# Queries and keys in quadrants of 32 partitions, block-shaped query copies without a mask, maxima over two banks, a new order of work, and products of zeros in the attentions of both layers

## The chip, the cores and the metric

The kernel runs on the eight cores of one Trainium2 chip. Each core computes two of the sixteen sequences (numbered 0 and 1 below) with its own copy of all weights, and the cores do not talk to each other. The metric is the device time in microseconds (us) of one execution, taken on the slowest core. Shorter is better.

## The reference

Two transformer decoder layers run one after the other over `x` (16 sequences of 128 tokens, 128 features), both attending to a context `ctx` of the same shape. Cut to what matters:

```python
# layer 0: post-norm
x = layernorm(x + mha(x, x, x, sa_*))            # 16 heads of 8 features, biases
x = layernorm(x + mha(x, ctx, ctx, ca_*))
x = layernorm(x + moe(x))                        # 8 experts, ReLU, 128->512->128, top 2 of 8
# layer 1: pre-norm
xn = rmsnorm(x);  x = x + mha(xn, xn, xn, mask)  # scores where mask == 0 become -65504
xn = rmsnorm(x);  x = x + mha(xn, ctx, ctx, mask2)
xn = rmsnorm(x);  x = x + shared_expert(xn) + moe(xn)   # 8 + 1 experts, SiLU

def mha(xq, xk, xv, ...):
    q, k, v = xq @ wq + bq, xk @ wk + bk, xv @ wv + bv      # split into 16 heads of 8
    scores = einsum('bqhd,bkhd->bhqk', q, k) / sqrt(8)
    return einsum('bhqk,bkhd->bqhd', softmax(scores), v) @ wo + bo
```

So there are four attentions ("stages" 0 to 3: self and cross in layer 0, self and cross in layer 1) and two groups of experts, after stage 1 and after stage 3.

## The kernel before

**Pieces and their order.** The work is cut into named pieces, `name.sequence.stage...`. One string, `ORDER`, lists them all. Each engine's program walks that list (`pieces()`) and issues the pieces that are its own, so the string fixes the order of instructions on every engine, and semaphores do the rest: an engine whose next instruction waits holds everything behind it. Nothing is reordered at run time. The two sequences are interleaved by the list, as are the experts of one sequence with the attention of the other.

**One attention stage of one sequence** goes through these pieces:

- `kproj`, `qproj` (PE, lines 363 to 378): keys, values and queries, with features on partitions. Keys and queries come out doubled (`twice` in the host code): the 128 features are taken as two halves `a` of 64, and each half stands on partitions 0 to 63 and again on 64 to 127.
- `kh`, `ab` (ACT line 633 or 637, then DVE line 749 or 753): keys are split into a rounded part `KHM` and the rest, so that the two copies in `AB` hold a high and a low part.
- `ka` (DVE line 765) and `kc` (POOL line 1048): `A`, four copies of `AB`, each with a column of zeros and ones that leaves one head's 8 features.
- `qh`, `qf` (ACT lines 646, 650): rounded and full queries, times the scale 1/sqrt(8). `qa` (DVE line 780): `QA`, two masked copies of `QH`. `ql` (POOL lines 1056, 1060): the low part `QF - QH`, then two masked copies into `QB`. `kb` (POOL line 1069): a copy of half of `A` into `KB`, whose other half holds, from the start of the kernel, the rows that pick a head's maximum.
- `s1` (PE line 409, in stages 2 and 3 with a mask product, line 408): scores with queries on partitions, four heads to a bank of 512 columns, only to find each row's maximum: `mx` (DVE line 786), one reduction for each bank. `nm` negates the maxima, `nt` (PE line 433) turns them, and `sc` (ACT line 657) and `sd` (DVE line 810) copy them into rows 64 to 95 and 96 to 127 of `QB`.
- `s2` (PE lines 465 to 470): scores with keys on partitions, minus the maximum. `ex` (ACT line 666): the exponential of a bank. `av` (PE line 481): values times exponentials, with the sum in a ninth row. `ot0` (DVE), `ot1` (ACT), `tk` (PE line 493): out of PSUM and turned back, four transposes in one piece. `nr` (DVE lines 823 to 840): division by the sum.
- `hb`, `at`, `op` (PE, ACT, PE line 502): turned, copied, output projection. `rs` (DVE line 874): the residual is added out of PSUM, then moments (layer 0) or the sum of squares (layer 1). `pw` (POOL line 1087): the power of -1/2. `yn`, `fm`, `ns` (DVE, PE line 511, ACT line 683): the normed input of the next stage.

**Experts.** `h` (PE line 530) is four products of 128 columns in float32, `hr` (ACT line 702) ReLU or (line 707) tanh, `hs` (DVE line 971) the rest of SiLU, `y` (PE line 550) the second product, `ad` (DVE line 988) the sum. `j1`, `j2` norm between the layers. `masks` (DVE lines 910 to 926) turns the loaded masks into what the PE adds and into the floor of a row's maximum.

**Products of zeros.** `keep_clock` (line 348) issues products of a tile of zeros into a bank that is free. Before the change they stand only in layer 0, inside `s1`, `s2` and `fm`.

**PSUM.** Eight banks, four for each sequence: SC0, SC1, OB and TB.

## Time and profile before

| | |
|---|---|
| time, median of 3 runs | 161.45 us (160.71 to 161.5) |
| profiled execution, its own time | 160.65 us |
| its span on the slowest core (core 6) | 158.9 us |
| spans of the eight cores | 155.9 to 158.9 us |
| PE busy, LDWEIGHTS busy | 145.9 us (92%), 120.0 us (76%) |
| DVE busy | 104.5 us (66%) |
| ACT busy | 76.4 us (48%) |
| POOL busy | 48.6 us (31%) |
| chain that ended last | PE 79%, DVE 12%, issue 3%, DMA 2%, ACT 1% |

How to read it: the span runs from the first to the last instruction on the core, and the time of an execution is some 1.75 us more than the slowest span (160.65 - 158.9).
### The profile page before, as it was taken

Reading aid. Unit: us, or ns where it says so; the run is one execution under the profiler, and the core shown is the slowest. Engines: PE = TensorE matmul, PEld = TensorE weight load, DVE = VectorE, ACT = ScalarE, POOL = GpSimd, SP = SyncE. Lnnn points to the kernel's source line nnn. Section 1 sums busy time; section 2 is a strip of 40 time slices with the busy share of each in tenths; the row PEclk is TensorE's granted clock in tenths of the full one; section 3 lists DMA queues with packets and bytes.
Section 4 is the critical chain, followed back from the end, with each engine's and each line's share of the span. In section 5 each row is a group of like instructions: output and inputs, shape, how many; then the busy total and the mean of one; then the engine's idle time right before and its main releaser. Section 6 shows DMA issues by size and latency. Waiting matters only on the chain.

```text
span 158.9 us, 3414 instructions; the slowest of 8 cores (155.9 to 158.9 us)
## 1 busy us (share of the span) xinstructions
PE 145.9 (92%) x1218; PEld 120.0 (76%) x1218; DVE 104.5 (66%) x320; ACT 76.4 (48%) x209; POOL 48.6 (31%) x94
## 2 busy tenths in 40 slices
PE   6997799979999999999999939999689999999993
PEld 1954566646578999999997717696458899999993
DVE  0459785695957542663776798684897764757563
ACT  3644356548355665648537503637408334424330
POOL 4575706839230030110902189201750010000000
PEclk9999999999999999999999995999999999999999
DMA  5999999899950000000000000000000000000001
GB/s 141 166 232 268 248 333 239 288 322 308 319 192 5 0 0 0 4 0 0 4 2 0 0 2 4 0 0 4 0 0 0 6 0 0 0 4 0 0 4 33
DMA packets 7088, 12.42 MB, mean 78 GB/s; under 512 B 920, under 2 KB 2080, under 8 KB 7072
## 3 DMA queue, kind: packets, MB, share of 16 engines
q1 hardware_dynamic: 6784, 12.13, 27.1%
q8 instruction: 10, 0.16, 0.4%
q10 hardware_dynamic: 288, 0.08, 0.2%
q14 instruction: 6, 0.05, 0.1%
HBM read 12.07 MB, written 0.13 MB: 77 GB/s over the span
## 4 chain that ended last, share of the span: by engine, by line
PE 79%; DVE 12%; issue 3%; DMA 2%; ACT 1%
PE SC L530 20%; PE TB L550 10%; PE OB L550 9%; DVE MX L786 6%; PE SC L468 5%; PE SC L470 4%; PE OB L481 3%; PE TB L378 3%; PE SC L409 3%; PE SC L465 3%; PE SC L363 2%; DMA XF<-x_feat 2%; PE TB L493 2%; PE TB L348 2%; PE SC L348 2%
## 5 line engine op out<-in xcount | busy, mean ns | idle before, releaser
L1087 POOL TENSOR_TENSOR RD<-RE,EXPN 128x1 f32<-128x1 f32 x12 | 6.6, 550 | 61.3 <-DVE RE L857 34.9
L666 ACT ACTIVATE PT<-SC 128x512 f32<-128x512 f32 x32 | 18.7, 597 | 12.8 <-PE SC L470 12.3
L702 ACT ACTIVATE HT<-SC,CV 128x128 f32<-128x128 f32 x64 | 18.1, 368 | 10.7 <-PE SC L530 7.2
L468 PE MATMUL SC<-QA,A 128*128 128x256 f32 x64 | 21.1, 354 | 2.2 <-ACT QB L657 1.0
L786 DVE TENSOR_REDUCE MX<-SC 128x4 f32<-128x512 f32 x24 | 16.1, 686 | 4.1 <-PE SC L409 3.7
L530 PE MATMUL SC<-XT,W1b 128*128 128x128 f32 x144 | 18.2, 276 | 0.1
L530 PEld LDWEIGHTS SC<-XT,W1b 128*128 128x128 f32 x144 | 17.1, 192 | 0.5 <-issue 0.5
L707 ACT ACTIVATE HT<-SC 128x512 f32<-128x512 f32 x18 | 10.5, 597 | 14.3 <-PE TB L550 7.2
L971 DVE SCALAR_TENSOR_TENSOR HT<-HT,SC 128x512 f32<-128x512 f32 x18 | 12.2, 684 | 7.7 <-ACT HT L707 7.5
L530 PE MATMUL SC<-XT,W1a 128*128 128x128 f32 x128 | 16.9, 278 | 0.0
L470 PE MATMUL SC<-QB,KB 128*128 128x256 f32 x64 | 16.6, 283 | 0.0
L468 PEld LDWEIGHTS SC<-QA,A 128*128 128x128 f32 x64 | 12.5, 195 | 4.5 <-issue 2.0
L530 PEld LDWEIGHTS SC<-XT,W1a 128*128 128x128 f32 x128 | 15.4, 192 | 0.6 <-issue 0.2
L1048 POOL TENSOR_SCALAR A<-AB,CV 128x256 fp32r<-128x256 f32 x24 | 11.7, 502 | 10.9 <-DVE AB L753 10.0
L470 PEld LDWEIGHTS SC<-QB,KB 128*128 128x128 f32 x64 | 12.4, 193 | 0.5
L409 PE MATMUL SC<-A,QA 128*128 128x512 f32 x24 | 12.1, 539 | 0.7 <-DVE MX L786 0.3
L780 DVE TENSOR_SCALAR QA<-QH,CV 128x256 fp32r<-128x256 f32 x16 | 9.3, 619 | 3.4 <-ACT QH L646 3.0
L550 PE MATMUL TB<-W2b,HT 128*128 128x128 f32 x80 | 10.6, 277 | 0.0
L550 PEld LDWEIGHTS TB<-W2b,HT 128*128 128x128 f32 x80 | 9.6, 192 | 0.2 <-issue 0.2
L683 ACT ACTIVATE XT<-OB,CV 128x128 f32<-128x128 f32 x10 | 4.0, 405 | 11.3 <-PE OB L511 11.2
L657 ACT ACTIVATE QB<-TB 32x128 fp32r<-32x128 f32 x16 | 4.3, 268 | 10.0 <-PE TB L433 9.5
L988 DVE SCALAR_TENSOR_TENSOR X<-OB,G,X 128x128 f32<-128x128 f32 x16 | 5.5, 349 | 5.4 <-PE OB L550 4.8
(149 smaller groups left out, 300.8 us busy)
## 6 DMA issues: line engine op xcount, KB each, us to landing
W1b<-w SPq DMA_DIRECT2D x9, 256.0 KB, 6.9
W2b<-w SPq DMA_DIRECT2D x9, 256.0 KB, 9.6
W1a<-w SPq DMA_DIRECT2D x8, 256.0 KB, 7.9
W2a<-w SPq DMA_DIRECT2D x8, 256.0 KB, 9.2
WA<-att_w SPq DMA_DIRECT2D x3, 384.0 KB, 10.7
RV<-rows SPq DMA_DIRECT2D x1, 548.0 KB, 8.7
MI<-masks SPq DMA_DIRECT2D x1, 512.0 KB, 10.6
WA<-att_w SPq DMA_DIRECT2D x2, 192.0 KB, 3.3
```

What stands on the lines that cost most here:

```text
L409: pe.matmul(o[:], QA[b][:, a, j, :], A[b][:, a], start=st < 2, stop=True, skip_group_check=True).then_inc(s1[b], 1)
L468: pe.matmul(half, A[b][:, a, 2 * c2 + cc, :], QA[b][:, a], start=st < 2, stop=False, skip_group_check=True)
L470: i = pe.matmul(half, KB[b][:, a, 2 * c2 + cc, :], QB[b][:, a], start=False, stop=True, skip_group_check=True)
L530: i = pe.matmul(SC[x % 2][b][:, c * S:(c + 1) * S], W1[l][:, e, c * 128:(c + 1) * 128], XT[(1, 4)[l]][b][:], start=True, stop=True)
L550: i = pe.matmul(y_bank(b, x), HT[x % 2][b][:, c, :], W2[l][:, e, c, :], start=c == 0, stop=c == HC - 1, skip_group_check=True)
L666: act.activation(PT[b][:, u, :], s2_bank(b, u)[:], ACT.Exp).then_inc(ex[b], 1)
L702: i = act.activation(HT[x % 2][b][:, c, :], SC[x % 2][b][:, c * S:(c + 1) * S], ACT.Relu, bias=B1[:, e, c:c + 1])
L707: act.activation(HT[x % 2][b][:].rearrange("p c t -> p (c t)"), SC[x % 2][b][:], ACT.Tanh, scale=0.5).then_inc(th[b], 1)
L780: i = dve.tensor_scalar(QA[b][:, :, j, :], QH[b][:], col(QM + j), None, ALU.mult)
L786: dve.tensor_reduce(MX[b][:, a, j, :], s1_bank(b, g)[:].rearrange("p (c k) -> p c k", c=CS), AX.X, ALU.max).then_inc(mx[b], 1)
L971: dve.scalar_tensor_tensor(HT[x % 2][b][:].rearrange("p c t -> p (c t)"), HT[x % 2][b][:].rearrange("p c t -> p (c t)"), 1.0, SC[x % 2][b] ...
L1048: i = pool.tensor_scalar(A[b][:, :, c, :], AB[b][:], col(CM + c), 1.0, ALU.mult, ALU.mult)
```

## The change

It does the following.

- **Quadrants.** `twice` now lays out quarters of 32 features: partitions 0 to 31 hold a quarter's high part and 32 to 63 its low part, and 64 to 127 the same for the next quarter. Queries of odd and even `j` then lie in different halves of the partitions, so `QA` is zero outside its half. The zeros are set once at the start, and ACT writes the queries straight into place (`queries_hi`, two activations for each half of the partitions in stages 0 and 1, one in 2 and 3). `QH`, `QL` and DVE's `qa` are gone. The low part is one subtraction for each half, on 32 partitions (`queries_lo`).
- **KB** is made from `AB` by a scale and a bias for each partition: on POOL (`keys_again`), two parts in stages 0 and 2, four in 1 and 3, and the other two parts of stages 0 and 2 on ACT (`keys_shift_rows`, piece `kx`). The copies of the picking rows at the start are gone.
- **Maxima.** PSUM is one tile of four banks for each sequence, and `row_max` takes two banks in one reduction. The fourth `s1` waits for the first of these.
- **Copies of maxima.** `sd` moves from DVE to ACT.
- **Scale.** 1/sqrt(8) goes into the exponential; ACT's four preparing activations are gone.
- **Turning back** is cut in two pieces (`tk0`, `tk1`).
- **Residual.** In layer 0 the PE adds it (`ri`, a product of `X` with the identity, onto which `op` adds); DVE takes its moments straight from PSUM.
- **Norms.** The sum of squares takes in the epsilon through a 129th column; the norm between the layers has two joined operations in place of a standardisation, a product and a sum.
- **Products of zeros** are pieces of their own, `w0` to `w3`, and `w1` (before `s1`) and `w3` (before the norm's transpose) now stand in layer 1 too, two products each.
- **Order.** The whole string is new: both sequences start together, and the masks are prepared in stage 1 and no more among the experts.

```diff
 ORDER = """
-kproj.0.0 qproj.0.0 kh.0.0 qproj.1.0 kproj.1.0 qh.0.0 ab.0.0 qf.0.0 va.0.0 kc.0.0 qa.0.0 qh.1.0
...
+sc.1.0.1 ex.0.0.3 av.0.0.2 s2.1.0.1 ex.1.0.0 av.0.0.3 ri.0.0 ot1.0.0 s2.1.0.2 ex.1.0.1 tk1.0.0
+av.1.0.0 nr.0.0 ex.1.0.2 s2.1.0.3 av.1.0.1 ex.1.0.3 hb.0.0 kproj.0.1 ot0.1.0 at.0.0 av.1.0.2
...
-        X = each("X", [128, D])
+        XE = each("X", [128, D + 1])
+        X = [t[:, 0:D] for t in XE]
...
+        P = [ctx.enter_context(nc.psum_tensor(f"P_{b}", [128, 4 * 512], F32)) for b in range(NB)]
+        def banks(i):
+            return [P[b][:, 512 * i:512 * (i + 1)] for b in range(NB)]
+        OB, SC, TB = banks(0), [banks(1), banks(2)], banks(3)
...
-            def keep_clock(bank, n):
+            def keep_clock(b, k, st=0):
+                if k == 0:
+                    bank = OB[b]
+                elif k == 1:
+                    pe.wait_ge(ab[b], st + 1)
+                    bank = SC[0][b]
+                elif k == 2:
+                    pe.wait_ge(mx[b], 2 * st + 1)
+                    bank = SC[1][b]
+                else:
+                    pe.wait_ge(an[b], st + 1)
+                    bank = TB[b]
+                n = (4, 3 if st < 2 else 2, 2, 3 if st < 2 else 2)[k]
                 for _ in range(n):
                     pe.matmul(bank[:], WARM[:, 0, :], WARM[:].broadcast_to((128, 4, D)), start=True,
                               stop=True, skip_group_check=True)
...
                     pe.wait_ge(va[b], st + 1)
                     if st == 2:
...
+                    if st % 2 == 0:
+                        pe.wait_ge(kx[b], st // 2 + 1)
+                    pe.wait_ge(ql[b], 2 * st + 2)
                 if c2 == 0:
...
+            def residual_in(b, st):
+                pe.wait_ge(ot0[b], st + 1)
+                if st == 0:
+                    pe.wait_ge(x0, 1)
+                else:
+                    pe.wait_ge(xg[b], 1)
+                pe.matmul(OB[b][:, D:2 * D], ID, X[b][:], start=True, stop=False,
+                          skip_group_check=True)
...
             def out_proj(b, st):
                 pe.wait_ge(at_[b], st + 1)
-                pe.matmul(OB[b][:, D:2 * D], AT[b][:], WA[st][:, OW_:OW_ + D], start=True, stop=True)\
-                    .then_inc(op[b], 1)
+                pe.matmul(OB[b][:, D:2 * D], AT[b][:], WA[st][:, OW_:OW_ + D], start=st >= 2,
+                          stop=True, skip_group_check=True).then_inc(op[b], 1)
...
+            def queries_hi(b, st):
+                act.wait_ge(qp[b], st + 1)
+                for j in range(JS):
+                    rows = slice(HALF * j, HALF * (j + 1))
+                    if st < 2:
+                        for a in range(2):
+                            n = query_bias(st, a)
+                            i = act.activation(QA[b][rows, a, j, :], TB[b][rows, a * S:(a + 1) * S],
+                                               ACT.Identity, bias=CV[rows, n:n + 1])
+                    else:
+                        i = act.activation(QA[b][rows, :, j, :], TB[b][rows, 0:2 * S]
+                                           .rearrange("p (a t) -> p a t", a=2), ACT.Copy)
+                i.then_inc(qh[b], 1)
...
+            def keys_shift_rows(b, st):
+                act.wait_ge(ab[b], st + 1)
+                for c in range(2, CS):
+                    i = act.activation(KB[b][:, :, c, :], AB[b][:], ACT.Identity, scale=col(HM + c),
+                                       bias=col(SM + c))
+                i.then_inc(kx[b], 1)
...
-            def row_max(b, st, g):
-                a, j = divmod(g, JS)
-                dve.wait_ge(s1[b], 4 * st + g + 1)
-                dve.tensor_reduce(MX[b][:, a, j, :], s1_bank(b, g)[:].rearrange("p (c k) -> p c k", c=CS),
+            def row_max(b, st, a):
+                dve.wait_ge(s1[b], 4 * st + 2 * a + 2)
+                src = P[b][:, 512 * (1 - a):512 * (3 - a)]
+                dve.tensor_reduce(MX[b][:, a, :], src.rearrange("p (h k) -> p h k", h=JS * CS),
                                   AX.X, ALU.max).then_inc(mx[b], 1)
...
+                                      dst.bitcast(F32), NEG / SCALE, 8.0 / SCALE, ALU.add, ALU.min)\
                         .then_inc(ca[b], 1)
-            def shift_copy(b, st, a):
-                dve.wait_ge(nt[b], 2 * st + a + 1)
-                dve.tensor_copy(QB[b][96:128, a, 1, :], TB[b][96:128, 256 + a * S:256 + (a + 1) * S])\
-                    .then_inc(sd[b], 1)
...
-                                         accum_out=SS[b][:]).then_inc(ln[b], 1)
-                dve.wait_ge(ln[b], k + 1)
-                dve.tensor_scalar(RE[b][:], SS[b][:], D * EPS, None, ALU.add).then_inc(re[b], 1)
+                dve.scalar_tensor_tensor(SQ[b][:], XE[b][:], 1.0, XE[b][:], ALU.mult, ALU.mult,
+                                         accum_out=RE[b][:]).then_inc(re[b], 1)
...
-                dve.tensor_tensor(dst[:], OB[b][:, D:2 * D], X[b][:], ALU.add).then_inc(ln[b], 1)
                 if st < 2:
-                    dve.wait_ge(ln[b], k + 1)
-                    moments(b, dst[:], k + 1)
-                else:
+                    moments(b, OB[b][:, D:2 * D], k)
+                else:
+                    dve.tensor_tensor(X[b][:], OB[b][:, D:2 * D], X[b][:], ALU.add)\
+                        .then_inc(ln[b], 1)
...
             def junction_moments(b):
+                k = norm_base(2)
                 dve.wait_ge(acc[b], NE)
-                moments(b, X[b][:], norm_base(2))
+                moments(b, X[b][:], k)
+                dve.scalar_tensor_tensor(YG[b][:], X[b][:], MV[b][:, 0:1], row("n3_g"),
+                                         ALU.subtract, ALU.mult).then_inc(ln[b], 1)
             def junction_squares(b):
                 k = norm_base(2)
-                standard(b, YG[b][:], X[b][:], 2).then_inc(ln[b], 1)
+                dve.wait_ge(rd[b], 3)
                 dve.wait_ge(ln[b], k + 3)
-                dve.tensor_tensor(RR[b][:], YG[b][:], row("n3_g"), ALU.mult).then_inc(ln[b], 1)
-                dve.wait_ge(ln[b], k + 4)
-                dve.tensor_tensor(X[b][:], RR[b][:], row("n3_b"), ALU.add).then_inc(ln[b], 1)
-                squares(b, k + 5)
+                dve.scalar_tensor_tensor(X[b][:], YG[b][:], RD[b][:, 0:1], row("n3_b"),
+                                         ALU.mult, ALU.add).then_inc(ln[b], 1)
+                squares(b, k + 4)
...
             def normal(b, i):
                 if i < 2:
-                    standard(b, YN[b][:], RR[b][:], i).then_inc(yn[b], 1)
+                    standard(b, YN[b][:], OB[b][:, D:2 * D], i).then_inc(yn[b], 1)
                 else:
...
-                                   ALU.subtract).then_inc(qm[b], 1)
-                pool.wait_ge(qm[b], st + 1)
                 for j in range(JS):
-                    i = pool.tensor_scalar(QB[b][0:HALF, :, j, :], QL[b][:],
-                                           CV[0:HALF, QM + j:QM + j + 1], 1.0, ALU.mult, ALU.mult)
-                i.then_inc(ql[b], 1)
+                    rows = slice(HALF * j, HALF * j + 32)
+                    pool.tensor_tensor(QB[b][rows, :, j, :], QF[b][rows],
+                                       QA[b][rows, :, j, :].bitcast(F32), ALU.subtract)\
+                        .then_inc(ql[b], 1)
+                    pool.wait_ge(ql[b], 2 * st + j + 1)
             def keys_again(b, st):
-                if st % 2 == 0:
-                    pool.wait_ge(ka[b], st // 2 + 1)
-                pool.wait_ge(kc[b], st + 1)
-                pool.tensor_scalar(KB[b][0:HALF].rearrange("p a c t -> p (a c t)"),
-                                   A[b][0:HALF].rearrange("p a c t -> p (a c t)"), 1.0, 1.0,
-                                   ALU.mult, ALU.mult).then_inc(kb[b], 1)
+                pool.wait_ge(ab[b], st + 1)
+                for c in range(CS if st % 2 else 2):
+                    i = pool.tensor_scalar(KB[b][:, :, c, :], AB[b][:], col(HM + c), col(SM + c),
+                                           ALU.mult, ALU.add)
+                i.then_inc(kb[b], 1)
...
             pool.memset(EXPN[:], -0.5).then_inc(c_one, 1)
             for b in range(NB):
...
                 pool.memset(NM[b][:].bitcast(F32), 0.0)
...
-            pool.tensor_copy(KB[1][HALF:], shift_picks()).then_inc(c_one, 1)
-            pool.wait_ge(c_one, 3)
```

What the order does on ACT at the start. Before (`QH` and `QF` are the queries, `KHM` the keys, `QB<-TB` the copy of maxima, `PT` an exponential; `_0` and `_1` are the sequences):

```order
L633 ACTIVATE KHM_0<-SC0_0,CB,CV 128x128 x2
L646 ACTIVATE QH_0<-TB_0,CB 128x128 x2
L646 ACTIVATE QF_0<-TB_0,CB 128x128 x2
L646 ACTIVATE QH_1<-TB_1,CB 128x128 x2
L646 ACTIVATE QF_1<-TB_1,CB 128x128 x2
L633 ACTIVATE KHM_1<-SC0_1,CB,CV 128x128 x2
L657 ACTIVATE QB_0<-TB_0 32x128
L623 ACTIVATE IDB<-CV 128x128
L666 ACTIVATE PT_0<-SC1_0 128x512
L657 ACTIVATE QB_0<-TB_0 32x128
```

And now (`QA` is the block-shaped query copy, `KB` the keys' second tile, `P` the PSUM tile):

```order
L632 ACTIVATE KHM_0<-P_0,CV 128x128 x2
L632 ACTIVATE KHM_1<-P_1,CV 128x128 x2
L622 ACTIVATE IDB<-CV 128x128
L648 ACTIVATE QA_0<-P_0,CV 64x128 x4
L671 ACTIVATE KB_0<-AB_0,CV 128x2x128 x2
L671 ACTIVATE KB_1<-AB_1,CV 128x2x128 x2
L660 ACTIVATE QF_0<-P_0,CV 128x128 x2
L648 ACTIVATE QA_1<-P_1,CV 64x128 x4
L660 ACTIVATE QF_1<-P_1,CV 128x128 x2
L678 ACTIVATE QB_0<-P_0 32x128
L688 ACTIVATE QB_0<-P_0 32x128
L693 ACTIVATE PT_0<-P_0 128x512 x2
```

Sequence 1's keys now stand ahead of sequence 0's queries, four `KB` copies and sequence 1's queries stand ahead of sequence 0's first copy of maxima.

What it does on DVE in stage 1 of sequence 0. Before, from the first maxima of that stage:

```order
L786 TENSOR_REDUCE MX_0<-SC0_0 128x4
L786 TENSOR_REDUCE MX_0<-SC1_0 128x4
L786 TENSOR_REDUCE MX_0<-OB_0 128x4
L794 TENSOR_SCALAR NM_0<-MX_0 128x2x4
L874 TENSOR_TENSOR RR_1<-OB_1,X_1 128x128
L853 BN_STATS BN_1<-RR_1 128x6
L855 BN_AGGR MV_1<-BN_1 128x2
L857 TENSOR_SCALAR RE_1<-MV_1 128x1
L810 CAST QB_0<-TB_0 32x128
L786 TENSOR_REDUCE MX_0<-SC0_0 128x4
L862 TENSOR_SCALAR YN_1<-RR_1,MV_1,RD_1 128x128
L794 TENSOR_SCALAR NM_0<-MX_0 128x2x4
```

And now, over the same work (`MZ`, `MA` and `MF` are made from the masks `MI`):

```order
L811 TENSOR_REDUCE MX_0<-P_0 128x8
L880 TENSOR_SCALAR YN_1<-P_1,MV_1,RD_1 128x128
L820 TENSOR_SCALAR NM_0<-MX_0 128x2x4
L811 TENSOR_REDUCE MX_0<-P_0 128x8
L925 TENSOR_SCALAR MZ<-MI 128x256 x2
L926 TENSOR_SCALAR MA<-MI 128x1024
L933 TENSOR_REDUCE MF<-MA 128x2 x2
L937 TENSOR_SCALAR MF<-MF 128x4
L938 TENSOR_SCALAR MF<-MF 128x4
L941 TENSOR_TENSOR MF<-MF 128x4
L820 TENSOR_SCALAR NM_0<-MX_0 128x2x4
```

The mask block stands between sequence 0's last maxima of the stage and their negation; the additions `RR` and the copies into `QB` are gone.

What it does on DVE in layer 1, from the maxima of stage 2 of sequence 1 back to the keys before them. Before:

```order
L753 TENSOR_TENSOR AB_1<-SC0_1,KHM_1 128x256
L765 TENSOR_SCALAR A_1<-AB_1,CV 128x2x128 x2
L780 TENSOR_SCALAR QA_1<-QH_1,CV 128x2x128 x2
L775 COPY VA0_1<-SC1_1 128x16x8
L874 TENSOR_TENSOR X_0<-OB_0,X_0 128x128
L846 SCALAR_TENSOR_TENSOR SQ_0,SS_0<-X_0 128x128
L849 TENSOR_SCALAR RE_0<-SS_0 128x1
L786 TENSOR_REDUCE MX_1<-SC0_1 128x4
```

And now:

```order
L796 TENSOR_SCALAR A_1<-AB_1,CV 128x2x128 x2
L806 COPY VA1_0<-P_0 128x16x8
L784 TENSOR_TENSOR AB_0<-P_0,KHM_0 128x256
L890 TENSOR_TENSOR X_0<-P_0,X_0 128x128
L866 SCALAR_TENSOR_TENSOR SQ_0,RE_0<-X_0 128x129
L811 TENSOR_REDUCE MX_1<-P_1 128x8
```

The masked copies `QA_1` are gone, and the values copy stands ahead of this piece of the list.

## Rows read from the trace of the kernel before

**Rows 1.** Spans and granted TensorE clock of single cores

```profile
core 0: 158.0 us, clock 0.968
...
core 6: 158.9 us, clock 0.989
core 7: 155.9 us, clock 1.000
```

**Rows 2.** Busy us by stretch; then PEclk, DMA share, GB/s

```profile
core 6: us, PE busy (x) PEld busy (x) DVE busy (x) ACT busy (x) POOL busy (x), PEclk, DMA share, GB/s
10.65:47.20 36.55, 32.42 (x275) 21.62 (x273) 27.53 (x74) 18.17 (x45) 19.23 (x36) 1.00 0.95 283
47.20:83.10 35.90, 35.90 (x314) 33.85 (x313) 20.86 (x81) 21.77 (x78) 6.40 (x11) 1.00 0.01 3
83.10:117.90 34.80, 29.95 (x248) 21.43 (x248) 26.79 (x80) 15.68 (x39) 15.68 (x27) 0.95 0.00 1
117.90:156.50 38.60, 38.54 (x356) 37.22 (x356) 25.45 (x78) 14.90 (x30) 0.55 (x2) 1.00 0.01 1
90.00:95.00 5.00, 2.54 (x17) 1.65 (x16) 4.77 (x14) 1.39 (x5) 3.67 (x6) 1.00 0.00 2
95.00:100.00 5.00, 4.98 (x22) 3.85 (x23) 4.17 (x11) 2.15 (x6) 4.81 (x9) 0.66 0.02 3
```

**Rows 3.** Products of zeros (line 348): PE and PEld busy, PEclk, by stretch

```profile
10.65:47.20 36.55, 7.65 (x28) 2.31 (x26) 1.00 0.95 283
83.10:117.90 34.80, 0.00 (x0) 0.00 (x0) 0.95 0.00 1
```

**Rows 4.** Masked query copies (line 780): DVE busy, PEclk, DMA share, GB/s, by stretch

```profile
10.65:47.20 36.55, 3.97 (x6) 1.00 0.95 283
83.10:117.90 34.80, 3.62 (x6) 0.95 0.00 1
```

**Rows 5.** Page, costliest groups: form, count | busy, mean ns | idle before

```profile
L666 ACT ACTIVATE PT<-SC 128x512 f32<-128x512 f32 x32 | 18.7, 597 | 12.8 <-PE SC L470 12.3
...
L786 DVE TENSOR_REDUCE MX<-SC 128x4 f32<-128x512 f32 x24 | 16.1, 686 | 4.1 <-PE SC L409 3.7
...
L780 DVE TENSOR_SCALAR QA<-QH,CV 128x256 fp32r<-128x256 f32 x16 | 9.3, 619 | 3.4 <-ACT QH L646 3.0
...
L657 ACT ACTIVATE QB<-TB 32x128 fp32r<-32x128 f32 x16 | 4.3, 268 | 10.0 <-PE TB L433 9.5
```

**Rows 6.** Groups kept apart by form, same columns

```profile
L810 DVE CAST QB<-TB 32x128 fp32r<-32x128 f32 x16 | 4.7, 297 | 2.8 <-PE TB L433 2.4
...
L816 DVE COPY OT<-OB 128x256 f32<-128x256 f32 x8 | 3.4, 423 | 2.5 <-PE OB L481 2.4
...
L775 DVE COPY VA<-SC 128x128 f32<-128x128 f32 x8 | 2.2, 278 | 0.0
...
L637 ACT ACTIVATE KHM<-SC,CV 128x256 fp32r<-128x256 f32 x4 | 1.9, 477 | 0.9 <-PE SC L363 0.9
```

**Rows 7.** Timeline of DVE: both sequences' first moments

```profile
24.50 0.29 DVE L853 BATCH_NORM_STATS2 BN<-RR 128x6 f32<-128x128 f32 x1
...
32.93 0.29 DVE L853 BATCH_NORM_STATS2 BN<-RR 128x6 f32<-128x128 f32 x1
```

**Rows 8.** Timeline of DVE: first and last instruction of the mask block

```profile
50.26 0.49 DVE L910 TENSOR_SCALAR MZ<-MI 128x256 f32<-128x256 int32 x2
...
52.44 0.17 DVE L926 TENSOR_TENSOR MF<-MF 128x4 f32<-128x4 f32 x1
```

**Rows 9.** Timeline of ACT: start, length, what

```profile
6.81 0.62 ACT L646 ACTIVATE QH<-TB,CB 128x128 fp32r<-128x128 f32 x2 [0.36 <-PE TB L378]
```

**Rows 10.** Chain that ended last, 8 to 20 us: start, length, what

```profile
8.90 1.45 PE OB L348 x4
10.36 0.65 PE SC L348 x3
11.00 0.25 PE SC L409
...
13.40 0.31 DVE QB L810
...
18.70 0.48 PE SC L409
```

**Rows 11.** Tile MI, core 6: issue of its transfer and time to landing

```profile
L330 SPq DMA_DIRECT2D MI<-masks x1: 768/768/768, 21.0 to 21.0; - x1
...
DMA to landing us min/median/max: 10.6/10.6/10.6
```

**Rows 12.** Tile MI, core 7: the same

```profile
L330 SPq DMA_DIRECT2D MI<-masks x1: 1054/1054/1054, 22.4 to 22.4; - x1
...
DMA to landing us min/median/max: 11.7/11.7/11.7
```

**Rows 13.** Timeline of DVE, 98 to 118 us

```profile
98.33 1.30 DVE L780 TENSOR_SCALAR QA<-QH,CV 128x256 fp32r<-128x256 f32 x2 [0.25 <-ACT QH L650]
...
113.35 1.50 DVE L780 TENSOR_SCALAR QA<-QH,CV 128x256 fp32r<-128x256 f32 x2
114.77 0.27 DVE L874 TENSOR_TENSOR X<-OB,X 128x128 f32<-128x128 f32 x1
...
116.23 0.74 DVE L903 TENSOR_SCALAR YN<-X,RD 128x128 f32<-128x128 f32 x1
```

293 lines of the change are left out of this document (132 added, 161 removed).

## The prediction

> **What bounds the kernel now.** I read the spans of all cores first [rows 1]. The fastest and the slowest lie 3.0 us apart; the slowest, core 6, ran at a mean clock of 0.989, so the clock matters by about a microsecond and no more. Then I cut core 6's span where the kind of work changes [rows 2]. From 47.2 to 83.1 us (experts of layer 0) and from 117.9 to 156.5 us (experts of layer 1) PE is never idle, 35.90 of 35.90 and 38.54 of 38.60 us: nothing that leaves another engine shortens these 74.5 us, and every product added there costs its length. In the two attention stretches it is otherwise. From 10.65 to 47.2 us PE stands idle 4.1 of 36.55 us, and 7.65 us more are products of zeros [rows 3], fill for waiting. From 83.1 to 117.9 us it stands idle 4.85 of 34.80 us, with no fill, and the clock's mean is 0.95; the five microseconds from 95 to 100 ran at a mean of 0.66 (part of them at 1.2 GHz), behind the five in which PE was idlest (2.54 busy). That cost at most 0.34 x 5 = 1.7 us. What PE waits for is DVE: it is busy 27.53 of 36.55 us and 26.79 of 34.80 us (75 and 77%), ACT 18.17 and 15.68 us (50 and 45%), POOL 53 and 45% [rows 2]. Each sequence is one long chain, both need DVE in turn, and a finished product often waits until DVE is free. So the gain is to be had in the two attention stretches, 71 us in all, by what leaves DVE, as long as ACT does not take its place.
>
> **The change part by part, layer 0's attention (10.65 to 47.2 us).** From DVE go:
> - the masked query copies, 3.97 us in six instructions [rows 4]. Their mean over the kernel is 619 ns [rows 5];
> - the copies of odd maxima, eight of 297 ns: 2.4 us [rows 6];
> - three residual additions of some 0.29 us. The nearest row with a length is the first moments, 0.29 us [rows 7]: 0.9 us;
> - half the maxima's starts. Sixteen reductions of 512 columns take 686 ns each [rows 5]. DVE's copies out of PSUM take 278 ns for 128 and 423 ns for 256 columns [rows 6], 1.13 ns a column, so 512 more columns are 580 ns: my estimate for 1024 is 1.27 us, and eight of them save 0.8 us. Bounds: nothing saved (1.37 us each), or half (0.69).
>
> To DVE comes the mask block, which stood among the experts, where nobody waited for it: 50.26 to 52.61 us, 2.35 us [rows 8]. PE gets four residual products in layer 0, which it can issue while it waits for the exponentials: nothing, or 0.9 us if all four (at most 0.22 us each, as long as a product of 512 zeros [rows 10]) fall on the path. DVE ends at 27.5 - 3.97 - 2.4 - 0.9 - 0.8 + 2.35 = 21.8 us.
>
> To ACT come the copies of odd maxima, eight of 0.27 us (2.2 us, the same form as line 657's [rows 5]); the extra pair of query activations, a pair being 0.62 us [rows 9], in three stages of the four: 1.9 us; and four scaled copies of keys. Of these the trace has no instance from SBUF; the nearest are line 637's of the same size, 474 ns [rows 6], bounds 0.27 us (the smallest activation) and 0.60 us (an exponential of twice the size [rows 5]). I take 0.5: 2.0 us. ACT ends at 18.2 + 6.1 = 24.3 us. So the busiest engine beside PE falls from 27.5 to 24.3 us. If only that difference comes out, the stretch is 3.2 us shorter; if waiting shrinks in proportion (36.55 / 27.53 = 1.33), 4.3 us.
>
> A walk along the chain gives where it comes from. The projections end at 8.90 us [rows 10], now with sequence 0's queries last. ACT then does what the new order lists: sequence 0's queries (1.25 us), four key copies (2.0), 0.62, sequence 1's queries 1.25, 0.62, two copies of maxima 0.54. It ends at 15.2 to 15.3 us, while before the second copy ended at 13.7 [rows 10]: sequence 0 is 1.6 us **later**. But sequence 1's queries are ready at 14 us, and its first scores stood at 18.70 us [rows 10]: it is some 4.5 us **earlier**. Before, sequence 0's first moments stood at 24.50 and sequence 1's at 32.93 us [rows 7]; I expect some 24.6 and 28. In stage 1 both run closely together; sequence 0's chain loses the addition, waits behind sequence 1's masked copies and half of the transposes, and gains the mask block of 2.35 us right behind its last maxima, of which its first two exponentials (1.2 us) hide half. Its first expert, at 47.2 us before, I expect at 43.6 us. I take **-3.6 us**, between the two values above.
>
> **The masks' landing** could add to it. Their transfer is issued at 21.0 us and lands 10.6 us later, at 31.6 us; on core 7 it is 22.4 + 11.7 = 34.1 us [rows 11, 12]. By the walk DVE comes to them at about 33 us. Cost 0 to 1.1 us on the core where it lands last, and that is the core with the shortest span [rows 1]: I take 0, and 1 for the bound.
>
> **Layer 1's attention (83.1 to 117.9 us).** From DVE go 3.62 us of masked copies [rows 4], 2.4 us of copies, about 0.8 us of maxima and 1.2 us by the shorter norms (four additions or scalings of up to 0.29 us, by the same row as above): 26.8 falls to 18.8 us. ACT rises from 15.7 to some 20.5 us (2.2 and 2.0 us as above, and one more query activation in each of three). Four of these masked copies stood on a chain by themselves: 1.30 us at 98.33 between sequence 0's queries and its scores, and 1.50 us at 113.35, behind which stood sequence 0's residual (114.77) and norm (116.23, itself 0.74 us) before its first expert [rows 13]. In their place comes 0.3 us of ACT: about 1 us each. PE is now next: even if it never idled and never slowed, the stretch would be 34.8 - 4.85 - 1.7 = 28.25 us, plus what is added to it. Added are two products of zeros at six places in this stretch, twelve of 0.216 us (0.65 us for three [rows 10]): 2.6 us, so no less than 30.9 us. Where such a product falls into idle time it costs nothing. The gain lies between 0.0 (they all fall on the path and the rest is only reshuffled) and 3.9 us. By the chain it is 2 us of masked copies, 0.7 of norms, 0.5 of turning back in halves, 1.0 of the slow clock, less 1.2 us, nearly half of the twelve products, for those that do not fall into a gap: **-3.0 us**.
>
> Not all masked copies are equal: their mean is 619 ns [rows 5], the pair at 113.35 took 750 each while POOL worked on keys and low queries, and the norm at 116.23 took 0.74 us beside the same [rows 13]. The Trainium skill (SBUF — State Buffer, section Who interferes with whom) says that a DVE instruction of this kind and a POOL instruction exclude each other for their whole length. That speaks against the change: POOL's work does not shrink, so by the rule a part of the waiting passes to the norm and to `ka`. Put at a third of the 2 us, the sum would be 0.7 us higher; the rows alone do not ask for that.
>
> **The expert stretches.** PE is full there, and each stretch gets one pair of products of zeros, 0.43 us: **+0.9 us**. That the fourth score product now waits for a whole reduction of two banks, and two score products come before the first, I put at nothing: before, the pair of reductions stood ahead of the negation too. If DVE idles meanwhile it costs 0.5 us a stage.
>
> **Weighed against it.** A product of zeros waits for its own condition (keys, maxima or the division), and in PE's row everything of the other sequence stands behind it. The Trainium skill says so in general (TensorE: Matmul & The Clock Gate, section The mechanism: products start and end in program order, only weight loads overlap). In layer 0 such products were there before and took 7.65 us [rows 3] in a stretch with 4.1 us idle. If by that order half of the twelve in layer 1 are not hidden but all twelve are paid, my sum is 1.4 us higher, 157.1 us, still in the forecast.
>
> **Sum.** -3.6 - 3.0 + 0.9 = -5.7 us on a span of 158.9 us: 153.2 us. The profiled execution took 160.65 us, so it would be 155.0. It lay 0.8 us under the median of the runs (161.45), so the median would be **155.7 us**.
>
> **The rivals.**
> 1. *ACT takes DVE's place (slower).* It is the only engine with more work, at 66% in layer 0, and a fixed row puts key copies and the other sequence's queries ahead of the copies of maxima. For it: the 1.6 us of the walk at the start. Against: before, ACT idled ahead of exponentials for 12.8 us [rows 5]. Price: 1.6 us in each of the four stages, +6.4, and masks +2.3 in full, less four masked pairs of 1 us on the chain, +0.9 for PE: +5.6 us, 167.0 us. It decides from 1.7 us a stage on, where it has eaten the 6.6 us.
> 2. *Only layer 0 gains.* Layer 1's stretch stays at its length because PE fills it with the twelve products: -3.6 + 0.9 and the masks' 1.0 late: 159.7 us; with half of layer 1's, 158.3.
> 3. *Both holes close.* With DVE at 60% the sequences no longer queue for it: layer 0 by 5.5 us (all idle time, 4.1, and 1.4 us of fill), layer 1 by 3.9 and the expert stretches unchanged but for 0.9: 161.45 - 8.5 = 152.9, and 151 if the fill of layer 0 goes further.
> 4. *The masks hold DVE.* If stage 1 comes to them at 31 us, the latest core waits 3 us and everything of both sequences with it: 158.7 us.
>
> **How the numbers follow.** The forecast has 0.45 (154 to 157.5 us), the third rival 0.22, the second 0.15, the fourth 0.05, the first 0.13. The range leaves out the first rival nearly whole and the far end of the third: 151.3 to 160.3 us. Half a per cent, 0.8 us, is what a measurement of this kernel can tell from no change. Faster by more: the forecast, the third, the fourth and two thirds of the second, 0.82; within it 0.05; slower 0.13.
>
> **What would show it.** Right: sequence 0's first moments at 24 to 25.5 us and sequence 1's near 28; the first expert product at 43 to 44.5 us; DVE under 22 us and ACT near 24 in the stretch before; a reduction of two banks near 1.27 us; no clock under 1.00 in layer 1's attention; some 32 us from the end of layer 0's last expert to layer 1's first, before 34.8. Wrong: ACT busy without a break while PE waits for copies of maxima; DVE waiting for the transfer of the masks; products of zeros in the chain that ended last in layer 1; a key copy on ACT over 0.6 us.

## The result, and the profile after

The changed kernel takes 164.95 us (median of 4 runs, 164.65 to 165.55), the kernel before 161.08 us beside it; the ratio is 1.027 with a 95% interval of 1.018 to 1.035. Run again later it was 1.027 (1.022 to 1.033). It is slower by 2.7%, and the forecast of 155.7 us, its range included, was wrong.

The spans of all cores lie at 160.6 to 162.8 us, where [rows 1] had 155.9 to 158.9:

```profile
core 0: 161.3 us, clock 1.000
...
core 4: 162.8 us, clock 1.000
```

The clock, which [rows 1] gave as 0.968 for core 0, is now 1.000 there. On core 4, the slowest: first the very window of [rows 2], then four stretches cut at this kernel's own marks (its first product of scores, its first expert product, the end of layer 0's last one, layer 1's first):

```profile
10.65:47.20 36.55, 33.20 (x276) 21.42 (x273) 20.96 (x48) 25.23 (x67) 20.77 (x39) 1.00 0.93 275
11.63:50.61 38.98, 35.06 (x301) 22.57 (x299) 22.56 (x54) 25.69 (x68) 21.25 (x39) 1.00 0.85 251
50.61:85.73 35.12, 35.12 (x296) 33.71 (x295) 16.72 (x63) 22.53 (x79) 6.24 (x11) 1.00 0.01 2
85.73:123.23 37.50, 33.75 (x280) 22.31 (x280) 22.20 (x62) 20.87 (x53) 17.39 (x31) 1.00 0.00 1
123.23:160.25 37.02, 37.01 (x339) 35.55 (x337) 22.65 (x68) 13.77 (x29) 0.55 (x1) 1.00 0.01 2
```

Beside [rows 2] the reader is to see that the loads moved the way that was forecast and the lengths did not. DVE's busy time in layer 0's attention fell from 27.53 to 22.56 us and ACT's rose from 18.17 to 25.69; in layer 1's attention DVE fell from 26.79 to 22.20 (less than forecast: 18.8), ACT rose to 20.87 (20.5), and the clock is 1.00 where it was 0.95. Yet the first stretch is 38.98 us long and the third 37.50, against 36.55 and 34.80. The same form of row for the groups that were estimated:

```profile
L811 DVE TENSOR_REDUCE MX<-P 128x8 f32<-128x1024 f32 x16 | 19.5, 1221 | 8.6 <-PE P L410 8.3
```

```profile
L671 ACT ACTIVATE KB<-AB,CV 128x256 fp32r<-128x256 f32 x8 | 4.3, 591 | 0.1
```

A maximum over two banks takes 1221 ns (my estimate was 1.27 us), a key copy on ACT 591 ns over both layers and 0.52 us for the first four (0.5). The chain that ended last:

```profile
PE 86%; DVE 5%; ACT 3%; issue 2%; DMA 2%
PE P L532 19%; PE P L552 19%; PE P L356 7%; PE P L474 6%; PE P L461 5%; PE P L410 4%; PE P L463 4%; DVE MX L811 4%; PE P L371 3%; PE P L386 3%; PE P L458 3%; PE P L488 3%; DMA XF<-x_feat 2%; PE P L409 2%; PE P L434 2%
```

PE stands for 86% of it, 79% before; DVE fell from 12 to 5%. The products of zeros (L356) are 7%.

For all later comparisons I cut each core's timeline at the same five marks and took the mean of the eight cores. Where two orders put the first expert product at another place among the attention's last pieces, only the sum of a layer's two stretches compares. "First scores" is when the first product of scores starts; it varies from execution to execution (8.6 to 9.4 us among the kernels that share the old start), so a few tenths there mean nothing. The ratios are of whole executions, each against the kernel before run beside it, and go by the slowest core; the columns are means of cores of one execution, so the two need not agree to the tenth.

| kernel | first scores | L0 attention | L0 experts | L0 sum | L1 attention | L1 experts | L1 sum | ratio to before, 95% interval |
|---|---|---|---|---|---|---|---|---|
| before | 9.0 | 36.7 | 36.1 | 72.8 | 34.5 | 38.6 | 73.1 | 1 |
| after | 10.0 | 39.8 | 35.1 | 74.9 | 37.5 | 37.0 | 74.5 | 1.027 (1.018-1.035) |
| after_again | 10.1 | 39.8 | 35.1 | 74.9 | 37.5 | 37.0 | 74.5 | 1.027 (1.022-1.033) |
| no_l1_zeros | 10.1 | 40.1 | 34.7 | 74.8 | 38.1 | 36.8 | 74.9 | 1.031 (1.026-1.035) |
| no_zeros | 10.3 | 40.5 | 34.5 | 75.0 | 37.6 | 36.8 | 74.4 | 1.028 (1.022-1.034) |
| masks_late | 9.6 | 39.9 | 36.4 | 76.3 | 37.5 | 37.0 | 74.5 | 1.033 (1.029-1.036) |
| old_order | 9.1 | 40.1 | 36.8 | 76.9 | 35.9 | 40.1 | 76.0 | 1.039 (1.036-1.041) |
| before_two_bank | 9.4 | 40.2 | 36.1 | 76.4 | 36.7 | 38.5 | 75.1 | 1.031 (1.028-1.034) |
| old_order_chain | 8.9 | 37.5 | 36.8 | 74.2 | 33.1 | 38.5 | 71.6 | 0.995 (0.993-0.997) |
| after_one_bank | 9.8 | 39.9 | 35.1 | 75.0 | 36.8 | 37.0 | 73.9 | 1.025 (1.020-1.029) |
| after_chain | 10.4 | 40.0 | 35.1 | 75.1 | 37.8 | 37.0 | 74.8 | 1.028 (1.025-1.031) |
| after_start | 9.8 | 38.8 | 35.1 | 73.9 | 37.5 | 37.0 | 74.5 | 1.013 (1.009-1.017) |
| best_dve | 8.6 | 37.5 | 36.8 | 74.3 | 33.6 | 38.5 | 72.1 | 0.999 (0.997-1.002) |
| old0_new1 | 8.5 | 37.2 | 37.5 | 74.6 | 38.4 | 36.8 | 75.2 | 1.022 (1.016-1.028) |
| new0_old1 | 8.5 | 41.0 | 37.7 | 78.7 | 33.4 | 38.5 | 71.9 | 1.024 (1.018-1.030) |
| after_unlock | 9.1 | 43.6 | 35.1 | 78.8 | 37.5 | 37.0 | 74.5 | 1.052 (1.047-1.056) |
| res_dve | 8.8 | 37.5 | 36.6 | 74.1 | 33.2 | 38.5 | 71.7 | 0.996 (0.993-0.999) |
| res_dve_zeros | 9.4 | 37.4 | 35.9 | 73.3 | 33.4 | 38.5 | 71.9 | 0.993 (0.990-0.996) |

Between before and after the loss sits in three places: 1.0 us ahead of the first scores, 2.1 us in layer 0, 1.4 us in layer 1. Two runs are not in this table, before_sd_act (ratio 1.001, 0.997 to 1.004) and best_pool (1.004, 1.001 to 1.007): in their profiled execution some cores ran longer at a lower clock than in the others, so only their times are used.

### The profile page after: what moved, and what is told of

It reads as the page before. It is cut to its first block, busy times and chain, and to the rows that moved or that the text cites. A ratio compares the mean times of both kernels' runs of the same rounds, so it can differ in the third digit from the quotient of the medians.

```text
span 162.8 us, 3442 instructions; the slowest of 8 cores (160.6 to 162.8 us)
## 1 busy us (share of the span) xinstructions
PE 151.1 (93%) x1242; PEld 120.4 (74%) x1242; DVE 87.8 (54%) x259; ACT 88.6 (54%) x241; POOL 51.5 (32%) x105
## 4 chain that ended last, share of the span: by engine, by line
PE 86%; DVE 5%; ACT 3%; issue 2%; DMA 2%
PE P L532 19%; PE P L552 19%; PE P L356 7%; PE P L474 6%; PE P L461 5%; PE P L410 4%; PE P L463 4%; DVE MX L811 4%; PE P L371 3%; PE P L386 3%; PE P L458 3%; PE P L488 3%; DMA XF<-x_feat 2%; PE P L409 2%; PE P L434 2%
## 5 line engine op out<-in xcount | busy, mean ns | idle before, releaser
L693 ACT ACTIVATE PT<-P 128x512 f32<-128x512 f32 x32 | 18.9, 598 | 11.5 <-PE P L463 10.8
L1097 POOL TENSOR_TENSOR RD<-RE,EXPN 128x1 f32<-128x1 f32 x12 | 6.7, 554 | 57.5 <-DVE RE L875 39.2
L730 ACT ACTIVATE HT<-P,CV 128x128 f32<-128x128 f32 x64 | 18.2, 371 | 11.3 <-PE P L552 7.8
L811 DVE TENSOR_REDUCE MX<-P 128x8 f32<-128x1024 f32 x16 | 19.5, 1221 | 8.6 <-PE P L410 8.3
L461 PE MATMUL P<-QA,A 128*128 128x256 f32 x64 | 20.4, 343 | 0.3 <-issue 0.3
L532 PE MATMUL P<-XT,W1b 128*128 128x128 f32 x144 | 18.9, 277 | 0.0
L552 PE MATMUL P<-W2b,HT 128*128 128x128 f32 x144 | 18.4, 275 | 0.0
L532 PEld LDWEIGHTS P<-XT,W1b 128*128 128x128 f32 x144 | 17.4, 192 | 0.4 <-issue 0.2
L552 PEld LDWEIGHTS P<-W2b,HT 128*128 128x128 f32 x144 | 17.2, 192 | 0.0
L532 PE MATMUL P<-XT,W1a 128*128 128x128 f32 x128 | 16.9, 276 | 0.0
L552 PE MATMUL P<-W2a,HT 128*128 128x128 f32 x128 | 16.9, 277 | 0.0
L552 PEld LDWEIGHTS P<-W2a,HT 128*128 128x128 f32 x128 | 15.7, 192 | 0.5
L532 PEld LDWEIGHTS P<-XT,W1a 128*128 128x128 f32 x128 | 15.7, 192 | 0.4
L356 PE MATMUL P<-WARM 128*128 128x512 bf16 x52 | 15.0, 398 | 0.0
```

The costliest lines, as they stand in the source:

```text
L356: pe.matmul(bank[:], WARM[:, 0, :], WARM[:].broadcast_to((128, 4, D)), start=True, stop=True, skip_group_check=True)
L461: pe.matmul(half, A[b][:, a, 2 * c2 + cc, :], QA[b][:, a], start=st < 2, stop=False, skip_group_check=True)
L532: i = pe.matmul(SC[x % 2][b][:, c * S:(c + 1) * S], W1[l][:, e, c * 128:(c + 1) * 128], XT[(1, 4)[l]][b][:], start=True, stop=True)
L552: i = pe.matmul(y_bank(b, x), HT[x % 2][b][:, c, :], W2[l][:, e, c, :], start=c == 0, stop=c == HC - 1, skip_group_check=True)
L693: act.activation(PT[b][:, u, :], s2_bank(b, u)[:], ACT.Exp, scale=SCALE).then_inc(ex[b], 1)
L730: i = act.activation(HT[x % 2][b][:, c, :], SC[x % 2][b][:, c * S:(c + 1) * S], ACT.Relu, bias=B1[:, e, c:c + 1])
```

## The experiments

**Products of zeros and the mask block: three runs that cleared the first suspects.** The edits are in the order alone:

```diff
 no_l1_zeros:  - w1.0.2 w1.1.2 w1.0.3 w3.0.2 w1.1.3 w3.1.2 w3.0.3 w3.1.3
 no_zeros:     - the same, and w1, w2, w3 of stages 0 and 1
 masks_late:   - masks.0 (behind sd.0.1.0)   + masks.0 (behind gates.0.0)
```

> The changed kernel without the 16 products of zeros in layer 1 (w1 and w3 of stages 2 and 3); layer 0 keeps its own. Theory Z (the added products cost their time on TensorE's queue): 16 x 0.216 = 3.5 us at most, of which about 12 stand in the attention hole, so the time falls by 2 to 3.5 us, from 165.0 to about 162, and the hole from the first scores of stage 2 to layer 1's first expert shrinks from 37.5 to about 35 us. Theory O (the new order of the work itself costs, the products fall into waits): the time stays within 0.8 us of 165.0, and the hole with it. Theory C (the products keep the clock): without them the clock falls in the hole as before, and the time does not fall or rises by up to 1 us.

> The changed kernel without any product of zeros in the attentions of both layers (w1 to w3, 42 products); the ten ahead of the first scores stay. If every product cost its 0.216 us on the chain, 42 x 0.216 = 9.1 us fall away less what the clock takes: Theory Z: 158 to 161. Theory O with the clock: in layer 0 the granted clock falls below 0.9 in some slices between 12 and 47 us and the time is 163 to 167, no better than with layer 0's products.

> The changed kernel with the mask block (2.9 us of VectorE) put back behind the gates of sequence 0, among layer 0's experts, where the kernel before had it. Theory M (the block stands on the chain in stage 1 of layer 0): sequence 0's shift in stage 1 comes 2.9 us sooner, the first expert comes 1.5 to 2.9 us sooner than 50.75 us, and the time falls by about 2, to 163. Theory O (TensorE's order holds the stage for other reasons, the block lies beside that): the first expert moves by less than 0.5 us and the time by less than 0.6.

Measured: 1.031, 1.028 and 1.033, none better than the changed kernel. Of the theories, Z is refuted twice: without layer 1's 16 products its attention is 0.6 us *longer*, not 2.5 shorter, and without all of them (48; the expectation miscounts them as 42) the first stretch is 0.7 us longer. Theory C came true (its time rose by 1.1 us, just over the 1 us that it named), and core by core its two sides come apart. Here is layer 1's attention in no_l1_zeros on core 0 and on core 6:

```profile
83.32:121.99 38.67, 32.88 (x269) 22.45 (x268) 22.19 (x62) 20.83 (x53) 17.33 (x31) 0.96 0.00 1
```

```profile
84.57:121.81 37.24, 31.44 (x268) 21.41 (x268) 22.21 (x62) 20.86 (x53) 17.38 (x31) 1.00 0.00 1
```

Three of its cores kept the clock at 1.00 and take 37.2 us; five fell to 0.96 and take 38.4 to 38.7. With the products all eight stay at 1.00 and take 37.5. So the twelve of this stretch cost 0.27 us, and save a core that would lose its clock 0.9 to 1.2. The four products among the experts cost 0.43 us in layer 0 and 0.21 in layer 1 (35.12 against 34.69, 37.01 against 36.80). For layer 0's attention, one window of core 6 of the changed kernel and of no_zeros, and between them the products of zeros alone (L356 of the changed kernel):

```profile
11.00:50.00 39.00, 34.97 (x299) 22.30 (x297) 22.71 (x54) 26.02 (x69) 21.51 (x40) 1.00 0.85 258
```

```profile
11.00:50.00 39.00, 6.95 (x26) 1.81 (x23) 1.00 0.85 258
```

```profile
11.00:50.00 39.00, 32.53 (x269) 21.28 (x269) 21.92 (x51) 25.87 (x68) 21.17 (x40) 0.91 0.87 261
```

The granted clock is 1.00 with the products and 0.91 without. 6.95 us of products went, yet TensorE's busy time fell by 2.44 us only: the other products took some 4.5 us longer at the lower clock. So 7% of the chain, as the page put it, was no net price. How much of it is waiting that stays, and how much a price that the lost clock takes back, these runs don't separate in layer 0, since none of the eight cores kept its clock there without the products. A share of the chain tells who was busy on it, not what would go away. M is refuted as well: with the block among the experts layer 0's attention stays at 39.9 us (39.8), and the block's place among the experts costs 1.2 us there. That left theory O.

**The operations without the order.**

```diff
 old_order: the changed kernel, its ORDER replaced by the one before, with
-qa.b.st   mx.b.st.0 .. .3   tk.b.st
+          mx.b.st.0 .1 (where .1 and .3 stood)   tk0.b.st tk1.b.st
+ri.b.st ahead of hb.b.st, kx.b.st ahead of kb.b.st, w0 to w3 where the zeros stood
```

> The changed kernel's operations (mask-free copies of the queries on ScalarE, two-bank maxima, quadrants, key copies with a bias, residual through TensorE, norms with one operation less) in the order of the kernel before, with layer 0's products of zeros where the kernel before had them and none in layer 1, and the mask block among the experts. Theory O (the order is what costs): 157 to 160, below the kernel before's 161.1, since the operations take 6 to 8 us from VectorE in each attention. Theory S (the operations themselves cost, through ScalarE's longer list and through scores that wait for two banks): 162 to 165, and the attention holes are as long as in the changed kernel (36 us to the first expert).

Measured 167.3 us, ratio 1.039: slower than the changed kernel. O is refuted for this pair, and S is right in kind but named 162 to 165 us: the changed operations cost 3.9% in the old order, and the new order took some of that back. So the operations were taken one by one.

**The step that was mis-sized.**

```diff
 before_two_bank (the kernel before; PSUM is one tile of four banks a sequence, as the reduction needs)
-for g in 0..3: reduce MX[a, j] <- s1_bank(g), 128x512    # four an attention
+for a in 0..1: reduce MX[a]    <- P[two banks], 128x1024 # two
-scores1 g == 3: pe.wait_ge(mx[b], 4 * st + 1)
+scores1 g == 3: pe.wait_ge(mx[b], 2 * st + 1)
 (the negation, the second scores and the first product with the values wait on the new count likewise)
```

> The kernel before with one edit: each half's two one-bank maxima become one two-bank maximum, which waits for both products of scores; the fourth product of scores waits for the whole of it. Theory L (the length of the chain counts: a shift waits 1.22 us of reduction after the second product in place of some 0.65): each half of each attention gets 0.5 us longer, 16 halves, of which a half to three quarters stand alone on the chain: + 3 to 6 us, 164 to 167. Theory V (VectorE's load counts): 16 x 0.1 us less work, the time stays within 1 us of 161.2.

> The kernel before with one edit: the odd copy of the shift (32 x 128) goes from VectorE to ScalarE, behind the even one. Theory L: the two copies no longer run side by side, + 0.27 us for each of 16 halves: up to 4.3 us, some 1.5 to 3 of them on the chain, 162.5 to 164. Theory V: 16 x 0.30 us leave VectorE, the time falls by 0.5 to 1.5 us, or stays.

Measured: 166.2 us, ratio 1.031: the two-bank maxima alone make the kernel before 5.0 us slower, 3.5 us in layer 0's attention and 2.2 in layer 1's, nothing in the expert stretches. It is not the clock: its five cores at 1.00 in layer 0's attention take 39.7 to 40.1 us there, the seven such cores of the kernel before 36.2 to 37.0. Theory L holds, V is refuted, although V's premise is true. The page of before_two_bank:

```profile
PE 147.1 (90%) x1218; PEld 120.9 (74%) x1218; DVE 103.7 (63%) x304; ACT 76.5 (47%) x209; POOL 48.6 (30%) x94
```

DVE's busy time is 103.7 us, and was 104.5; the kernel got slower with less work on it. before_sd_act, with the odd copy on ScalarE, is 1.001: neither theory's 1.5 us; the copy moves for nothing.

Why a maximum over two banks costs that much stands in the timeline. First the kernel before, core 6, at sequence 1's first scores (start, length, engine, line):

```profile
18.70 0.70 PE L409 MATMUL SC<-A,QA 128*128 128x512 f32 x2 [0.21 <-DVE QA L780]
...
19.20 0.69 DVE L786 TENSOR_REDUCE MX<-SC 128x4 f32<-128x512 f32 x1 [0.76 <-PE SC L409]
...
20.14 0.68 DVE L786 TENSOR_REDUCE MX<-SC 128x4 f32<-128x512 f32 x1
...
20.44 0.40 PE L409 MATMUL SC<-A,QA 128*128 128x512 f32 x1
...
20.77 0.63 PE L493 MATMUL TB<-CV,OT 128*128 128x128 f32 x4
```

Then before_two_bank, core 2, the same place:

```profile
18.94 0.70 PE L405 MATMUL P<-A,QA 128*128 128x512 f32 x2 [0.21 <-DVE QA L776]
...
20.05 0.42 DVE L813 COPY OT<-P 128x256 f32<-128x256 f32 x1 [1.36 <-PE P L477]
...
20.39 1.21 DVE L782 TENSOR_REDUCE MX<-P 128x8 f32<-128x1024 f32 x1
...
21.66 0.50 PE L405 MATMUL P<-A,QA 128*128 128x512 f32 x1 [0.82 <-DVE MX L782]
...
21.99 0.60 PE L489 MATMUL P<-CV,OT 128*128 128x128 f32 x4
```

Before, the first maximum starts 0.50 us behind the first product of scores and frees its bank at 19.89, and the fourth product follows 1.74 us behind the first. With two banks the reduction stands where the second of the two stood, behind the copy of the other sequence's values; it starts at 20.39, ends at 21.60, and the fourth product starts 2.72 us behind the first, 0.82 us of it named as a wait for that maximum. Both chains pay. Sequence 1's own negation, which started 2.16 us behind the first product, now starts 2.70 us behind it, and its turn (L433, L429) 3.49 in place of 2.53. And L493 and L489 are sequence **0**'s turn back to tokens, which stands on TensorE's queue behind the fourth product: it comes 0.98 us later. What TensorE waited ahead of its products of scores until a maximum was done, in us and times, sums this up over the whole kernel, for before, before_two_bank, after and after_chain (an experiment below: the new order with short maxima); the figures are those of at least five of the eight cores of each:

```profile
DVE MX L786: 1.1, 2
```

```profile
DVE MX L782: 6.6, 8
```

```profile
DVE MX L811: 5.5, 5
```

```profile
DVE MX L803: 1.1, 2
```

Two-bank maxima add 5.5 us of waiting at eight places, one an attention, to the kernel before, about what its mean span grew by (6.0 us). The Trainium skill says the same in general (PSUM — Partial Sum Buffer, section Engine vs sequencer instructions: products start and complete in program order, the other engines' queues are strictly in order).

**The chain shortened, in both orders.**

```diff
 old_order_chain, after_one_bank, after_chain (on old_order, after, after)
-reduce MX[a] <- two banks, 1024      +reduce MX[a, j] <- one bank, 512  (all three)
-sd on ScalarE behind sc              +sd on VectorE beside sc          (not after_one_bank)
```

> The changed kernel's operations in the order of the kernel before, as in the run old_order, but with one-bank maxima (four an attention, each released by one product) and the odd copy of the shift on VectorE, as before the change. Theory L: the 5 to 6 us that old_order lies above the kernel before fall away, and the time is 158.5 to 162. Theory Q (the queries' and keys' copies by ScalarE and GpSimd are what costs): 165 to 167, within 1.5 us of old_order's 167.3.

> The changed kernel in its own order, with four one-bank maxima in each attention: the first of each half behind its first product, the third behind the first shift. Theory L: the fourth product of scores waits 0.65 us in place of 1.22 and the shifts come 0.4 to 0.5 us sooner; time 161 to 164 (166 to 165 in the last runs before). Theory Q: 165 to 167, no gain.

> The changed kernel in its own order with both edits of old_order_chain: four one-bank maxima and the odd copy of the shift on VectorE, right behind its transpose and ahead of the half's last maximum. With it the four corners stand: two orders by two chains. Theory A (order and chain add up, the chain edits bring 7 us as they did in the old order): 159 to 160. Theory I (in the new order both sequences wait at the same time behind one TensorE queue, and that sets the stage whatever a single step takes): 163.5 to 165.5, within 1.5 us of after_one_bank's 165.4.

Measured 160.3, 165.4 and 166.1 us. The four corners, as ratios to the kernel before:

| | two-bank maxima, odd copy on ScalarE | one-bank maxima, odd copy on VectorE |
|---|---|---|
| order before | 1.039 | **0.995** |
| new order | 1.027 | 1.028 |

Theory L holds in the old order (it named 158.5 to 162 us) and Q, which blamed the copies by ScalarE and GpSimd, is refuted there. In the new order L fails: it named 161 to 164 for after_one_bank. Of after_chain A is refuted; I named 163.5 to 165.5, which 166.1 exceeds, though it lies within the 1.5 us of after_one_bank that I also named. Additive causes would not give this. In the old order the two edits are worth 4.4%; in the new order nothing, although there too the wait for maxima fell from 5.5 to 1.1 us (the rows above). So the loss has two causes, each of which is enough: long maxima, or the new order. (The new order brings with it the block of masks in stage 1 and layer 1's products of zeros; taking either out gained nothing, as seen.) For what the new order waits instead, here is the changed kernel's ScalarE, core 0, with the turn of the shift, a product of sequence 1's scores and sequence 0's second scores on TensorE:

```profile
9.10 2.08 ACT L671 ACTIVATE KB<-AB,CV 128x256 fp32r<-128x256 f32 x4
...
11.20 0.63 ACT L660 ACTIVATE QF<-P,CV 128x128 f32<-128x128 f32 x2
...
11.71 1.24 ACT L648 ACTIVATE QA<-P,CV 64x128 fp32r<-64x128 f32 x4
11.92 0.30 PE L434 MATMUL P<-CV,NM 128*128 128x128 f32 x1
...
12.98 0.63 ACT L660 ACTIVATE QF<-P,CV 128x128 f32<-128x128 f32 x2
13.24 0.47 PE L410 MATMUL P<-A,QA 128*128 128x512 f32 x1 [1.02 <-ACT QA L648]
...
13.63 0.27 ACT L678 ACTIVATE QB<-P 32x128 fp32r<-32x128 f32 x1
...
13.92 0.27 ACT L688 ACTIVATE QB<-P 32x128 fp32r<-32x128 f32 x1
...
14.46 0.28 PE L461 MATMUL P<-QA,A 128*128 128x256 f32 x1
```

The shift was turned at 11.92 to 12.22, but its copies (L678, L688) start at 13.63: ScalarE works off its row, key copies of both sequences, full queries, sequence 1's queries, full queries, without a break. A maximum that ends 0.5 us sooner only waits longer at this place. How long the copies wait differs by core, with the start: 1.4 us here, 0.5 us on core 4, whose first scores came at 11.63 us.

**Parts of the new order.**

```diff
 after_start (pieces ahead of the first scores)
-kproj.0.0 kproj.1.0 va.0.0 kh.0.0 qproj.1.0 va.1.0 kh.1.0 qproj.0.0 ab.0.0 ...
+kproj.0.0 qproj.0.0 kh.0.0 qproj.1.0 kproj.1.0 qh.0.0 ab.0.0 va.0.0 ... kh.1.0 ...
 after_unlock
-s1.1.0.0 s1.1.0.1 s1.1.0.2 mx.1.0.0 ... s2.0.0.0 s2.0.0.1   (w1.1.0 ahead of s1.0.0.0)
+s2.0.0.0 s2.0.0.1 w1.1.0 s1.1.0.0 s1.1.0.1 s1.1.0.2 mx.1.0.0
```

> The changed kernel with only its first 21 pieces, ahead of the first product of scores, in the sequence of the kernel before: sequence 0's query projection straight behind its keys', and its copies first on ScalarE. The first product of scores stood 1.0 us later (mean of the cores) than before the change. Theory S1 (that delay goes through to the end): first scores 1.0 us earlier and the time 0.8 to 1.1 us less than the changed kernel's, about 164. Theory S2 (sequence 1 is delayed by the same edit and holds the stage): less than 0.4 us.

> The changed kernel with sequence 1's first three products of scores, its first maximum and its products of zeros of stage 0 moved on all queues to behind sequence 0's second scores. Theory P (TensorE's queue: it stood 1.0 us at sequence 1's scores waiting for ScalarE's query copies while sequence 0's second scores were ready behind): sequence 0's first moments come 1 to 1.6 us sooner after the first scores (15.7 us in the changed kernel, 14.0 before), and the time falls by 0.5 to 1.5 us. Theory R (sequence 1's delay comes back at the stage's end): moments sooner, but the first expert and the time stay within 0.4 us.

Measured: after_start 163.6 us, ratio 1.013 where the changed kernel has 1.027: by the ratios 21 pieces at the start bring 1.4%, 2.3 us; the medians differ by 1.2 to 1.3 us, and the cores' mean span by 1.3 (161.9 to 160.6). That is more than S1 said, and S1's way was another: the first scores come only 0.2 us sooner in the mean. What changed is that they come at 9.6 to 10.0 us on all cores (before the edit 9.1 to 11.6), which takes 2.0 us off the slowest core, and that sequence 0's first moments follow them by 14.7 us, not 15.7, since its copies of maxima hardly meet a busy ScalarE any more. Rows of core 4:

```profile
8.28 2.07 ACT L670 ACTIVATE KB<-AB,CV 128x256 fp32r<-128x256 f32 x4
...
10.74 1.25 ACT L647 ACTIVATE QA<-P,CV 64x128 fp32r<-64x128 f32 x4
...
12.17 0.33 PE L433 MATMUL P<-CV,NM 128*128 128x128 f32 x1
...
12.66 0.27 ACT L677 ACTIVATE QB<-P 32x128 fp32r<-32x128 f32 x1
...
13.58 0.28 PE L460 MATMUL P<-QA,A 128*128 128x256 f32 x1
```

The shift is turned at 12.17 to 12.50 and copied at 12.66. after_unlock on the other hand is 168.6 us, 2.4% slower than the changed kernel. Theory P was wrong. In its trace (core 4) the shift is turned at 10.53 and its copies still start only at 12.23, behind ScalarE's row, with no product of sequence 1 in the way; and sequence 1's delayed maximum held VectorE's row for 3.57 us in front of sequence 0's second shift. R missed too. (An edit that moves a product and the reduction behind it on all queues is not the undoing of a wait on one.)

```diff
 old0_new1: layer 0's pieces from old_order_chain's ORDER, layer 1's from after_chain's, no zeros there
 new0_old1: layer 0's from after_chain's with after_start's first pieces and w1.1.0 ahead of
            s1.1.0.0, layer 1's from old_order_chain's; each joined at the same expert pieces
```

> One-bank maxima and the odd copy on VectorE, the old order for everything of layer 0, the new order for layer 1 (without its products of zeros). Theory A1 (layers add up): layer 0 as in old_order_chain (first scores 8.9, attention and experts 74.2 us), layer 1 as in after_chain (its attention and experts 74.8 us less some 0): 3.2 us over old_order_chain, about 163.5. Theory A0 (the new order's cost sits in layer 0): within 1 us of old_order_chain's 160.3.

> The same chain edits, the new order for layer 0 but with its first pieces in the sequence of the kernel before and sequence 1's products of zeros moved from ahead of sequence 0's first scores to ahead of its own, the old order for layer 1. Theory A1: layer 1 as in old_order_chain (71.6 us), layer 0 74 us: about 160 to 161. Theory A0: 163 or more.

Measured 164.3 us both. Layer 1's new order costs 3.6 us (75.2 against 71.6), near the 3.2 that A1 named; 3.1 of it stands on cores with a clock of 1.00 (attention 37.8 against 33.0, experts 36.8 against 38.5), the rest on the four cores that fell to 0.96. In layer 0 A1 failed: 78.7 us, 4.5 over the old order, and more than in any kernel with the whole new order but after_unlock. Against after_start, which has 73.9 us there, the excess has two parts. The attention takes 41.0 us and not 38.8, but seven of its eight cores fell to a clock of 0.92 or 0.96; the one at 1.00 takes 39.2. The experts take 37.7 us and not 35.1: their last pieces are in the old order here, joined to a new order that leaves less attention among them. Short maxima, the odd copy on VectorE and the place of w1.1.0 differ as well; which of all these it is I did not separate. What layer 1's new order waits for is seen in its waits; first old_order_chain (core 4), then old0_new1 (core 1), both at a clock of 1.00, each in its own stretch from the last expert product of layer 0 to the first of layer 1 (us waited, times, longest):

```profile
ACT PT L687 <- PE P L463: 5.7, 6, 2.0
```

```profile
ACT PT L687 <- PE P L463: 7.9, 11, 1.8
...
DVE MX L803 <- PE P L410: 2.2, 4, 1.1
```

The exponentials wait 7.9 us in eleven places for second scores where they waited 5.7 us in six, and maxima wait 2.2 us for scores, a row that is not among the longest fourteen of old_order_chain. Which single piece of the order makes it so stays open.

**Smaller terms, and a version that beats both.**

```diff
 best_dve:  -kx on ScalarE                    +kx on VectorE
 best_pool: -stage 2: two key copies by kx    +all four by GpSimd
 res_dve:   -ri (product of ID and X into the output's bank)
            +VectorE: RR = OB + X, moments and norm read RR   (as before the change)
 res_dve_zeros: res_dve  -w3.1.1  +w1.1.2 w1.0.3 w1.1.3 w3.0.2 w3.1.2 w3.0.3
```

> old_order_chain with the key copies for shift rows (kx, two an even stage) on VectorE in place of ScalarE. In old_order_chain one of these copies (1.11 us of ScalarE) stood in front of an expert's activations in layer 0's last experts, and that stretch was 0.66 us longer than before the change. Theory K (that copy is the cause): the stretch returns to 36.1 us, layer 0's attention loses up to 0.5 us, and the time is 159.0 to 159.8. Theory N: no change from 160.3.

> old_order_chain with stage 2's key copies all on GpSimd (four, as odd stages have them), stage 0's as they were. Theory K: the expert stretch ahead of it returns to 36.1 us and the time falls by 0.6 to 159.7, unless GpSimd's four copies (2.2 us) come too late for the second products of stage 2. Theory N: no change from 160.3.

> old_order_chain with layer 0's residual added by VectorE as in the kernel before (one addition of 128x128 more behind each output projection, into a tile of its own), and no product of the residual on TensorE. Theory T (the four products, 0.43 us each, cost their time where TensorE is full): the expert stretch of layer 0 falls by 0.43 us from 36.78, its attention by 0 to 0.5 less about 0.25 for each addition on the chain; time 159.5 to 160.1. Theory U (the addition is longer on the chain than the product): layer 0's attention + 0.5 us, time 160.3 to 161.

> res_dve with two more edits. Without sequence 1's three products of zeros at the end of layer 0's attention, which stand where TensorE is already full: the expert stretch falls by a further 3 x 0.216 = 0.65 us. And with 12 products of zeros in layer 1's attention (two ahead of each first scores but the very first, two ahead of three of the four norms). Theory Z (they keep the clock): every core's mean clock is 0.99 or 1.00 and the slowest core's span falls by 0.5 to 1 us more, time 158.3 to 159.3. Theory D (they delay what stands behind them): layer 1's attention + 0.5 to 1.5 us, time 159.5 to 160.5.

Measured: 161.1, 161.9, 160.6 and 159.9 us. Theory K looked strong in the trace of old_order_chain (core 5, ScalarE, layer 0's last experts):

```profile
78.16 1.15 ACT L724 ACTIVATE HT<-P,CV 128x128 f32<-128x128 f32 x4 [1.25 <-PE P L532]
...
79.17 1.11 ACT L671 ACTIVATE KB<-AB,CV 128x256 fp32r<-128x256 f32 x2
...
80.16 1.15 ACT L724 ACTIVATE HT<-P,CV 128x128 f32<-128x128 f32 x4
```

A key copy of 1.11 us stands between two activations of experts. But with it on VectorE the stretch stays at 36.78 us to the hundredth, and the kernel is no faster (0.999 against 0.995; layer 1's attention 0.5 us longer): a long instruction in front of a needed one costs nothing as long as TensorE has other products queued, as it does there. best_pool is no better. The residual: without its product layer 0's experts take 36.56 us, 0.22 less, for two passes of TensorE; the attention stays, and the time is the same (0.996). T is right in kind, half in size; the 160.6 us lie in U's range, but the longer attention that U named did not come. The other 0.44 us by which that stretch exceeds 36.12 I can't name. In res_dve_zeros three products of zeros less, at the end of layer 0's attention where TensorE has no gap, shorten the experts by 0.64 us, as expected (0.65). The twelve in layer 1's attention lengthen it by 0.2 us in the mean; by cores it is 0.45 us where the clock was 1.00 anyway (33.0 to 33.4), against the 0.9 that two cores of res_dve lost at 0.95 (33.9). Seven of eight cores run at a clock of 1.000 over the whole span, one at 0.978. So Z's clock came true, and the time is D's: 159.9 us (Z named 158.3 to 159.3, D 159.5 to 160.5), ratio 0.993 (0.990 to 0.996), which beats the kernel before by 0.7%, with old_order_chain (0.995) and res_dve (0.996) close by; between these three the intervals overlap.

## Why the prediction was wrong, step by step

1. *"What PE waits for is DVE."* This step failed, and all sums stood on it. In layer 0 the loads of DVE and ACT came out within about a microsecond of the forecast (in the window of [rows 2], 10.65 to 47.2 us, 20.96 and 25.23 us; said were 21.8 and 24.3); in layer 1's attention ACT did (20.87, said 20.5) and DVE did not (22.20, said 18.8). But turning a lower load into a shorter stretch, by the ratio 36.55 / 27.53, has no ground: 27.5 of 36.5 us is 75% busy and no bound. before_two_bank has less of DVE's time and costs 5 us. What the runs show in its place is the length of a sequence's chain plus what the other puts in front of it on an in-order queue: TensorE's wait for maxima there (6.6 us in place of 1.1), ScalarE's row in front of the copies of maxima here (1.4 us).
2. *"That the fourth score product now waits for a whole reduction of two banks ... I put at nothing."* In the order before this is the most expensive term of the change, +5.0 us, and I named it and priced it at zero, with 0.5 us a stage, 2 us in all, as its bound. (In the new order it can't be had back alone: after_one_bank is 1.025 against 1.027.) The reason given, that both reductions stood ahead of the negation before too, was not enough: the merged one starts later, behind the second product and a copy, and ends 0.5 us later behind the first product; and on TensorE's queue the fourth product, which waits for it, stands in front of the other sequence's turn back.
3. *The walk of sequence 0.* Right as far as it went: on core 4 the second copy of maxima ended at 15.54 us, said was 15.2 to 15.3; sequence 1's first scores stood at 14.59, its queries said to be ready at 14. (That the moment fits is in part luck, since the start differs by core: on core 0 the copy ended at 14.19. Counted from the end of the projections it is 6.4 and 6.8 us, said was 6.3.) Beyond it the walk stopped and I took a guess: first moments at 24.6 and 28 us were 26.50 and 31.10, the first expert at 43.6 us was 50.6. Rows of the changed kernel, core 4 (the scores that are sequence 1's, the odd copy, both moments):

```profile
14.59 0.47 PE L410 MATMUL P<-A,QA 128*128 128x512 f32 x1
...
15.16 0.81 PE L410 MATMUL P<-A,QA 128*128 128x512 f32 x2
...
15.27 0.27 ACT L688 ACTIVATE QB<-P 32x128 fp32r<-32x128 f32 x1
```

```profile
26.50 0.30 DVE L871 BATCH_NORM_STATS2 BN<-P 128x6 f32<-128x128 f32 x1 [0.46 <-PE P L508]
...
31.10 0.30 DVE L871 BATCH_NORM_STATS2 BN<-P 128x6 f32<-128x128 f32 x1 [0.19 <-PE P L508]
```

   Having found sequence 0 1.6 us late I still let it arrive on time. after_start shows that this delay was real: taking the start back was worth 1.3 us in the cores' mean and 1.4% in the ratio. I had the row of ScalarE written out and did not let it count.
4. *The masks.* No wait for their transfer, as forecast. Their work, 2.35 us in [rows 8], took 2.9 us beside GpSimd's key copies:

```profile
36.10 0.59 DVE L925 TENSOR_SCALAR MZ<-MI 128x256 f32<-128x256 int32 x2
...
36.61 0.89 DVE L926 TENSOR_SCALAR MA<-MI 128x1024 bf16<-128x1024 int32 x1
...
36.94 2.60 POOL L1079 TENSOR_SCALAR KB<-AB,CV 128x256 fp32r<-128x256 f32 x4
...
38.59 0.42 DVE L941 TENSOR_TENSOR MF<-MF 128x4 f32<-128x4 f32 x1
```

   The last of the six, 0.17 us in [rows 8], took 0.42. That agrees in direction with the rule cited in the prediction, that the two exclude each other (the Trainium skill, SBUF — State Buffer, section Who interferes with whom); by masks_late it is worth nothing on the path here.
5. *Layer 1's attention, -3.0 us.* In the changed kernel +3.0. The operations themselves are worth 1.4 us there, in the old order with short maxima (34.5 to 33.1, and as much on cores at a clock of 1.00, 34.4 to 33.0): right in sign, half in size. Two-bank maxima (+2.2 in the kernel before) and the new order (+3.6 in layer 1's sum) went unpriced.
6. *Twelve products of zeros, 1.2 us not hidden; +0.9 us in the expert stretches.* Where the clock is 1.00 either way, the twelve cost 0.27 us in the changed kernel and 0.45 in res_dve_zeros, and they keep the clock on the cores that would lose it. The two pairs among the experts cost 0.43 and 0.21 us, 0.64 in place of 0.9 (no_l1_zeros). The dearer case of the rule on program order (1.4 us) did not come for the zeros; the rule struck at another instruction, the fourth product of scores. In all, the expert stretches became 1.0 and 1.6 us shorter in the changed kernel, as I read it since its order begins them later, when less of the attention is left among them; that is not shown by a run of its own.
7. *The rivals.* The first one ended on the right side, with 0.13, but on a wrong price (167.0) and a mechanism that is only part of it: ScalarE's row in the first 5 us. None of the rivals was a longer chain by a coarser instruction, although the mechanism stood in the text as a side remark.

## To carry to other kernels

When each sequence is one chain and two of them share in-order queues, price a change by its latency at each hand-over and by what stands behind the waiting instruction on its queue, not by the busy time that it takes off an engine that is 75% busy. Merging two instructions into one that starts later and ends later saved its owner 0.15 us a pair here and, in the old order, cost TensorE 5.5 us of waiting at eight places. And a new order is to be measured apart from new operations: here each alone was enough for the loss, and undoing either one alone brought nothing back.

## What the runs showed of the hardware that I had not expected

- One reduction over two banks (1221 ns) is only 11% cheaper than two over one bank (2 x 686 ns, [rows 5]).
- Products of zeros are 7% of the page's chain, and 48 of them left out change the time by nothing (1.028 against 1.027), while the clock in the same window falls to 0.91. Where TensorE has no gap three of them cost 0.64 us, each about its own length, and a pair among the experts cost 0.43 us in layer 0 and 0.21 in layer 1.
- Whether a core loses its clock for a while is a matter of the core and the execution, and it shows as two lengths of one stretch: 37.2 us at 1.00 and 38.4 to 38.7 at 0.96 in layer 1's attention without the products, 37.5 on every core with them. A mean over cores mixes the two; compare cores of one clock.
- A residual addition by TensorE where it is full costs 0.22 us; on VectorE's chain it was worth the same within what could be measured.
